# Early combinations moved beside slots, a wider slot rhythm, and an end whose expert units begin at place 10 instead of 16

## Chip, cores and metric

The kernel runs on one core of one Trainium2 chip. The metric is the device time of one execution in microseconds (us); the median of several runs counts.

## What is computed

The input x has 8192 rows of 128 numbers, adj is 8192 x 8192. A graph layer is followed by a mixture of experts; of 16 experts each row takes the two with the highest gate values.

```python
sens = exp(-(1.0 / adj - 1.0) ** 2 / (2.0 * 0.5 * 0.5))
weights = where(adj < 1.0, sens, 0.0)
x = x + weights @ (layernorm(x) @ W + B)

z = layernorm(x)
topk_vals, topk_idx = top_k(z @ gate_w + gate_b, 2)
topk_w = softmax(topk_vals)
h = relu(einsum('bsh,ehf->bsef', z, w1) + b1)
expert_out = einsum('bsef,efh->bseh', h, w2) + b2
moe = sum(topk_w[..., None] * the two chosen rows of expert_out, axis=2)
x = x + (layernorm(z + moe) * gamma + beta)
```

## The kernel before

**Main loop.** The 8192 rows are 16 groups of 512. For each group, adj comes in 16 chunks of 1 MB into a ring of 8 buffers; each chunk is two steps, so there are 32 steps a group and 512 in all. A step turns eight 128 x 128 blocks on TensorE (PE, L1457), ScalarE (ACT) takes the exponential of the turned block (L711), and two steps later PE multiplies it with the messages (L1387, four instructions a step). Ahead of that, a chunk is masked by VectorE (DVE, L856), goes through a logarithm and an exponential on ACT (L699, L704), and is squared by DVE (L862). Each engine has its own queue, written out by hand: what stands behind a waiting instruction on an engine waits with it. Semaphores bind the queues.

**Gate.** Group g's gate is spread over the 32 steps of group g+1 (`gate_slot`): the sum is read out and added to x, normalised (y), turned, multiplied with the gate's weights; the two best experts are found, each row gets a place in its expert's region of a table in HBM, and GpSimd (POOL) scatters the rows there (`scatter`, 8 indirect DMAs of L665). `guess` on POOL (L613, L615) stands before it in POOL's queue.

**Batches.** `BATCHES = (7, 5, 3, 1)`: the groups' rows go through the experts in four batches. When a batch's rows are scattered, DVE builds its table in 17 small steps (`table_slot`): which expert each unit of 128 rows uses (`e_tab`), where the unit's rows lie (`r_tab`), and where each row's result will lie (`row_back`). SyncE (SP) writes zero rows behind each region (`pad`).

**Slots.** The units of the first two batches are done inside the main loop, in pairs. After the steps of `SLOT_STEP` PE takes a slot: the second layer of one pair (L1424), the first layer of the next (L1433), the turn of the one after (L1439). ACT copies and rectifies, DVE adds the bias (`add_pair_bias`, L1162) and waits for ACT before that; the bank that a slot used is free for another three places later when that is done (`bank_free`). The first batch has 38 slots from step 272, the second 30 from step 432, both every second step.

**Early combinations.** For nine of the groups of the first two batches (0 to 8), the results are put together inside the loop. `EARLY_GATE[h]` names the group whose `guess` stands before the gathers of combination h in POOL's queue; `gather_early` fetches two halves of four indirect DMAs each (L626 into `early_back`) into a ring of three halves. `EARLY_AT[h]` is the step at which DVE begins `early_slot`: places 0 and 1 add the two halves to z (L1178), 2 and 3 take the moments, 6 and 7 normalise and add (L1201, L1207). SP loads z (`load_early`, five steps ahead) and stores the result (`store_early`, nine steps behind); z has two buffers, and the load for h waits for the store of h - 2. Before each half or group of gathers POOL issues a carrier, a 1 x 1 product (L601, `carry`), and waits for it before the next.

**The end.** After step 511 a second loop runs over places i. The 62 units of the third and fourth batch go one a place: `load_rows` on SP (L478), `turn_tile`, `hidden` and `output` on PE (L1475, L1484, L1501), `fetch` and `add_bias` on DVE (L1249, L1257), `store_rows` on SP (L524). Unit v is at place `UNIT_AT` + v. The gate of group 15, its table and the last seven combinations (`combine_slot`, from place `starts[g]`) share the places. POOL gathers eight times for each late group (`gather_late`): groups 9 and 10 before the last scatter, 11 after it, and 12 to 15 when the results of their batch are stored (`results_there`).

Of the kernel before, what the change touches and what calls it, by code (L numbers as in the profile page):

```python
# [9 lines left out]
ALU = mybir.AluOpType  # L10
# [9 lines left out]
def gnn_moe_kernel(nc, x, adj, gnn_w, gnn_b, gate_w, gate_b, w1, b1, w2, b2, gamma, beta, out):  # L20
    N, D = x.shape
    E, _, F = w1.shape
# [4 lines left out]
    GROUPS = N // ROWS  # L27
# [4 lines left out]
    PPG = CHUNKS * PAIRS  # L32
    STEPS = GROUPS * PPG
# [11 lines left out]
    BATCHES = (7, 5, 3, 1)  # L45
# [13 lines left out]
    IN_LOOP = 2  # L59
    SLOT_EVERY = 2  # L60
    PAIR_FIRST = [UNIT0[b] // 2 for b in range(IN_LOOP)]
    NP = UNIT0[IN_LOOP] // 2
    NE = 2 * NP
    AT_STEP = [(FIRST[b + 1] + 1) * PPG + 16 for b in range(IN_LOOP)]
    SLOT_STEP = [AT_STEP[b] + SLOT_EVERY * i for b in range(IN_LOOP) for i in range(UNITS[b] // 2 + 2)]
    assert SLOT_STEP == sorted(set(SLOT_STEP)) and SLOT_STEP[-1] <= STEPS - 4

# [29 lines left out]

    EARLY_AT = (369, 378, 400, 409, 431, 440, 463, 503, 509)
    EARLY_GATE = (10, 10, 11, 11, 12, 12, 13, 14, 14)
    EARLY = len(EARLY_AT)  # L100
# [12 lines left out]
    with ctx:  # L113
# [222 lines left out]

        def table_step(b, at):

            m = at - (FIRST[b + 1] * PPG + TABLE_FROM)
            return m if 0 <= m < TABLE_STEPS else -1  # L340

# [4 lines left out]

        UNIT_AT = 16
        ROWS_AT = 7
        COMBINE_LONG = 8
        LATE = range(EARLY, GROUPS)  # L350
        starts = dict(zip(LATE, (20, 31, 52, 66, 76, 86, 96)))
        LAST = starts[GROUPS - 1] + COMBINE_LONG + 2
# [14 lines left out]
        def _(sp):  # L367
# [113 lines left out]
            for s in range(STEPS):  # L481
# [25 lines left out]
                for h in range(EARLY):  # L507
                    if s == EARLY_AT[h] + 9:
                        store_early(h)
                    if s == EARLY_AT[h] - 5:  # L510
                        load_early(h)
# [30 lines left out]
            for i in range(LAST + 2):  # L542
# [7 lines left out]
                if i == 11:  # L550
                    store_y(GROUPS - 1)
                for b in range(len(BATCHES)):
                    for e in pads_at(b, STEPS + i):
                        pad(b, e)
                for g in LATE:
                    if i == starts[g] - 6:
                        load_z(g)
                    if i == starts[g] + COMBINE_LONG + 1:
                        store_out(g)
                for h in range(EARLY):  # L560
                    if STEPS + i == EARLY_AT[h] + 9:
                        store_early(h)
# [6 lines left out]
        def _(pool):  # L569
# [29 lines left out]
            def carry():  # L599

                pool.tensor_tensor(pool_carrier[0:1, 0:1], pool_carrier[0:1, 1:2], pool_carrier[0:1, 2:3],  # L601
                                   ALU.mult).then_inc(carried, 1)
                carries[0] += 1
# [65 lines left out]
            for g in range(GROUPS):  # L669
# [4 lines left out]
                if g == GROUPS - 1:  # L674
                    gather_late(EARLY)
                    gather_late(EARLY + 1)
                scatter(g)
            for g in range(EARLY + 2, GROUPS):
                gather_late(g)

        @block.scalar
        def _(act):
# [138 lines left out]
            for i in range(LAST):  # L821
# [4 lines left out]
                for h in range(EARLY):  # L826
                    if STEPS + i == EARLY_AT[h] + 5:
                        guess_early(h)
                gate_slot(GROUPS - 1, i)
                for g in LATE:  # L830
# [3 lines left out]
        def _(dve):  # L834
# [376 lines left out]
            for g in range(GROUPS):  # L1211
# [7 lines left out]
                for m in range(PPG):  # L1219
# [14 lines left out]
                    else:  # L1234
                        gate_slot(g - 1, m - BEHIND)
                    for b in range(len(BATCHES)):
                        table_slot(b, table_step(b, s))
                    for h in range(EARLY):
# [62 lines left out]
            for i in range(LAST):  # L1301
                if 0 <= i - UNIT_AT - 1 < NT:
                    add_bias(i - UNIT_AT - 1)
                if 0 <= i - UNIT_AT + AHEAD < NT:
                    fetch(i - UNIT_AT + AHEAD)
                gate_slot(GROUPS - 1, i)
                for b in range(len(BATCHES)):
                    table_slot(b, table_step(b, STEPS + i))
                for h in range(EARLY):
# [5 lines left out]
        def _(pe):  # L1315
# [192 lines left out]
            for i in range(UNIT_AT + NT):  # L1508
# [4 lines left out]
                if 0 <= i - UNIT_AT < NT:  # L1513
                    output(i - UNIT_AT)
                gate_slot(GROUPS - 1, i)

# [25 lines left out]
```

## Time and profile before

| | us |
|---|---|
| median of 3 runs | 1734.9 |
| the runs | 1734.76 to 1737.79 |
| the profiled execution | 1742.14 |
| its span, first to last instruction | 1740.4 |

The profile is of one execution. Its times count from the span's start. PE is TensorE's matmul, PEld its weight load, SPq SyncE's queue. In a list of groups a row reads: line, engine, operation, output<-inputs, shapes, count | busy us, mean ns of one | idle time of the engine just before them and what ended it. In a list of waits: engine and what it waited to start <- what ended the wait: us in total, times, longest.

### The profile page before, as it was taken

To read this page: it belongs to the slowest core of one execution; us is meant where nothing else is said; L and a number is where in the kernel's file an instruction comes from. 1 tells how busy PE (TensorE), PEld (TensorE's weight loads), DVE (VectorE), ACT (ScalarE), POOL (GpSimd) and SP (SyncE) were. 2 spreads that over 40 slices of the span, in tenths; PEclk is the share of its full clock that TensorE was granted. 3 is DMA by queue.
4 is the path that set the end of the run, shared out by engine and by line. 5 is a ranking of instruction groups with operands and counts; after the bars stand their busy time and mean duration, and the time that the engine had idled before them with its cause. 6 is when DMAs were issued, how large, how long until landed. Compare 5 with 4: busy or idle time off the path is not lost. (4 is left out here: it accounts for less than half of the span.)

```text
span 1740.4 us, 24861 instructions
## 1 busy us (share of the span) xinstructions
PE 1617.4 (93%) x8336; PEld 1076.5 (62%) x8336; DVE 1499.2 (86%) x2345; ACT 1547.5 (89%) x1487; POOL 554.7 (32%) x353
## 2 busy tenths in 40 slices
PE   4999999999999999989999999989878999999682
PEld 3666666666666666656777776655445777765672
DVE  7999999999999999997777778989798978788856
ACT  5899999999999999999999999989778999997452
POOL 1001040403131313170300303756449450317635
PEclk9999999999999999999999999999899999999896
DMA  9559966766666676777877877767567787874454
GB/s 321 149 166 259 260 205 203 205 203 205 206 203 210 202 210 203 208 204 202 230 223 218 231 221 201 217 184 219 176 185 226 212 245 226 236 204 123 142 153 120
DMA packets 249965, 357.57 MB, mean 205 GB/s; under 512 B 21296, under 2 KB 107312, under 8 KB 249712
## 3 DMA queue, kind: packets, MB, share of 16 engines
q1 hardware_dynamic: 241520, 338.92, 67.2%
q0 software_dynamic: 8320, 17.06, 3.1%
q8 instruction: 69, 1.13, 0.3%
q14 instruction: 56, 0.46, 0.1%
HBM read 322.22 MB, written 35.80 MB: 206 GB/s over the span
## 5 line engine op out<-in xcount | busy, mean ns | idle before, releaser
L1387 PE MATMUL acc<-wT,msg 128*128 128x512 f32 x2048 | 976.6, 600 | 11.0 <-DVE yT L962 8.7
L711 ACT ACTIVATE wT<-tp 128x1024 f32<-128x1024 f32 x512 | 631.9, 1321 | 67.2 <-PE tp L1457 67.1
L1457 PEld LDWEIGHTS tp<-ident,chunk 128*128 128x128 f32 x4096 | 479.8, 142 | 214.5 <-issue 182.7
L862 DVE SCALAR_TENSOR_TENSOR chunk<-chunk 128x2048 f32<-128x2048 f32 x256 | 584.2, 2282 | 27.6 <-ACT chunk L704 27.2
L856 DVE SCALAR_TENSOR_TENSOR chunk<-chunk 128x2048 f32<-128x2048 f32 x256 | 583.5, 2280 | 2.3 <-DMA chunk<-in_adj_dram 2.3
L704 ACT ACTIVATE chunk<-chunk 128x2048 f32<-128x2048 f32 x256 | 566.8, 2214 | 0.1
L1457 PE MATMUL tp<-ident,chunk 128*128 128x128 f32 x4096 | 538.0, 275 | 19.8 <-DVE chunk L862 19.7
L1387 PEld LDWEIGHTS acc<-wT,msg 128*128 128x128 f32 x2048 | 352.0, 192 | 266.4 <-issue 258.3
L699 ACT ACTIVATE chunk<-chunk 128x4096 f32<-128x4096 f32 x118 | 464.4, 3935 | 12.5 <-DVE chunk L856 12.5
L601 POOL TENSOR_TENSOR pool_carrier<-pool_carrier 1x1 f32<-1x1 f32 x41 | 53.4, 1302 | 763.7 <-DVE row_now L1047 710.6
L665 POOL DMA_INDIRECT rows_in<-y,row_now x128 | 227.2, 1775 | 38.1 <-issue 38.1
L626 POOL DMA_INDIRECT early_back<-rows_out,row_back x72 | 132.6, 1841 | 19.6 <-issue 19.6
L613 POOL TENSOR_SCALAR spread<-mv_now 128x4 f32<-128x4 f32 x16 | 32.0, 2003 | 334.1 <-DVE mv_now L875 334.1
L1162 DVE TENSOR_TENSOR pair_out<-tp,blobs 128x128 f32<-128x128 f32 x128 | 31.3, 285 | 97.7 <-ACT pair_hT L724 95.8
L1424 PEld LDWEIGHTS tp<-blobs,pair_hT 128*128 128x128 f32 x512 | 66.9, 192 | 27.8 <-issue 27.3
L724 ACT ACTIVATE pair_hT<-tp,pair_w 128x128 f32<-128x128 f32 x256 | 73.8, 393 | 0.1
L1424 PE MATMUL tp<-blobs,pair_hT 128*128 x512 | 68.1, 276 | 0.0
L1433 PE MATMUL tp<-pair_rT,pair_w 128*128 128x128 f32 x512 | 67.6, 275 | 0.0
L1433 PEld LDWEIGHTS tp<-pair_rT,pair_w 128*128 128x128 f32 x512 | 62.5, 192 | 1.0 <-ACT wT L711 0.5
L626 POOL DMA_INDIRECT chunk<-rows_out,row_back x56 | 55.2, 985 | 16.3 <-issue 16.3
L615 POOL TENSOR_TENSOR rs<-spread,minus_half 128x4 f32<-128x4 f32 x16 | 49.9, 3120 | 1.3
L812 ACT ACTIVATE msg<-tp,chunk 128x128 f32<-128x128 f32 x124 | 38.7, 363 | 12.3 <-PE tp L1484 12.0
(141 smaller groups left out, 866.6 us busy)
## 6 DMA issues: line engine op xcount, KB each, us to landing
chunk<-in_adj_dram SPq DMA_DIRECT2D x256, 1024.0 KB, 5.7
pair_w<-first_layers SPq DMA_DIRECT2D x128, 129.0 KB
pair_in<-rows_in SPq DMA_DIRECT2D x128, 64.0 KB, 4.3
rows_out<-pair_out SPq DMA_DIRECT2D x64, 128.0 KB, 5.8
y_kept<-y SPq DMA_DIRECT2D x16, 256.0 KB
rows_in<-zeros SPq DMA_DIRECT2D x64, 64.0 KB
chunk<-rows_in SPq DMA_DIRECT2D x62, 64.0 KB, 1.9
rows_out<-chunk SPq DMA_DIRECT2D x30, 128.0 KB, 1.9
```

Source lines behind the costliest of these rows:

```text
L626: pool.indirect_dma_start(to, None, rows_out[b], bass.IndirectOffsetOnAxis(row_back[:, g, kb:kb + 1].bitcast(U32), 0)).then_inc(there, 16)
L665: pool.indirect_dma_start(rows_in, bass.IndirectOffsetOnAxis(row_now[:, k, b:b + 1].bitcast(U32), 0), y[:, b, :], None).then_inc(scattered ...
L699: act.activation(two, two, ACT.Ln, bias=TINY).then_inc(logged, 2)
L704: act.activation(slot(c), slot(c), ACT.Exp, scale=-1.0).then_inc(inverted, 1)
L711: act.activation(wT[:, s % WSLOTS, :], tp[place(s) % TSLOTS][:, :], ACT.Exp, scale=-2.0).then_inc(weighted, 1)
L724: ins = act.activation(pair_hT[:, i * P:(i + 1) * P], hid[:, i * P:(i + 1) * P], ACT.Relu, bias=pair_w[:, p % 2, h, F + t:F + t + 1])
L856: dve.scalar_tensor_tensor(out=slot(c), in0=slot(c), scalar=1.0, in1=slot(c), op0=ALU.is_lt, op1=ALU.mult).then_inc(masked, 1)
L862: dve.scalar_tensor_tensor(out=slot(c), in0=slot(c), scalar=2.0, in1=slot(c), op0=ALU.subtract, op1=ALU.mult).then_inc(squared, 1)
L1387: ins = pe.matmul(acc[:, :], msg[:, n, :], wT[:, (g * PPG + m) % WSLOTS, k * ROWS:(k + 1) * ROWS], start=(n == 0), stop=(n == 2 * PPG - 1))
L1424: ins = pe.matmul(results[:, h * D:(h + 1) * D], pair_hT[:, (h * FT + t) * P:(h * FT + t + 1) * P], second_layer(2 * p + h, t), start=(t = ...
L1433: ins = pe.matmul(hid[:, i * P:(i + 1) * P], pair_w[:, p % 2, h, t * P:(t + 1) * P], pair_rT[:, h * P:(h + 1) * P], start=True, stop=True)
L1457: ins = pe.transpose(tp[place(s) % TSLOTS][:, t * ROWS + b * P:t * ROWS + (b + 1) * P], chunk[:, c % RING, b, j:j + P], ident[:, :])
```

## The change

- The first batch's slots come every third step, the second's still every second.
- The early combinations begin at steps 404, 434, 439, 444, 462, 467, 472, 503 and 509, with other gates; z is loaded two steps ahead and stored eight behind.
- POOL's carrier is a semaphore increment without an instruction of the engine.
- The third batch's table takes two of its 17 slots a step. The units begin at place 10, their first rows are loaded at place 4. The last gate's places from 14 on go two at a time; the last table and its pads follow it at once; the late combinations have other starts.
- Only group 9 is gathered before the last scatter.

```diff
-    SLOT_EVERY = 2
+    SLOT_EVERY = (3, 2)
-    SLOT_STEP = [AT_STEP[b] + SLOT_EVERY * i for b in range(IN_LOOP) for i in range(UNITS[b] // 2 + 2)]
+    SLOT_STEP = [AT_STEP[b] + SLOT_EVERY[b] * i for b in range(IN_LOOP) for i in range(UNITS[b] // 2 + 2)]
...
-    EARLY_AT = (369, 378, 400, 409, 431, 440, 463, 503, 509)
-    EARLY_GATE = (10, 10, 11, 11, 12, 12, 13, 14, 14)
+    EARLY_AT = (404, 434, 439, 444, 462, 467, 472, 503, 509)
+    EARLY_GATE = (11, 12, 12, 12, 13, 13, 13, 14, 14)
...
-        def table_step(b, at):
-
-            m = at - (FIRST[b + 1] * PPG + TABLE_FROM)
-            return m if 0 <= m < TABLE_STEPS else -1
+        def table_slots(b, at):
+
+            n = at - (FIRST[b + 1] * PPG + TABLE_FROM)
+            each = 2 if b == len(BATCHES) - 2 else 1
+            return [m for m in range(each * n, each * (n + 1)) if 0 <= m < TABLE_STEPS]
...
-        UNIT_AT = 16
-        ROWS_AT = 7
+        UNIT_AT = 10
+
+        def gate_place(m):
+
+            return m if m < 14 else 14 + (m - 14) // 2
+
+        def table_place(b, i):
+
+            if b < len(BATCHES) - 1:
+                return table_slots(b, STEPS + i)
+            return [m for m in range(TABLE_STEPS) if gate_place(25) + 1 + m // 2 == i]
+
+        PADS_PLACE = gate_place(25) + 3
+        ROWS_AT = 4
...
-        starts = dict(zip(LATE, (20, 31, 52, 66, 76, 86, 96)))
+        starts = dict(zip(LATE, (16, 38, 47, 68, 76, 84, 92)))
...
-                    if s == EARLY_AT[h] + 9:
+                    if s == EARLY_AT[h] + 8:
                         store_early(h)
-                    if s == EARLY_AT[h] - 5:
+                    if s == EARLY_AT[h] - 2:
                         load_early(h)
...
-                pool.tensor_tensor(pool_carrier[0:1, 0:1], pool_carrier[0:1, 1:2], pool_carrier[0:1, 2:3],
-                                   ALU.mult).then_inc(carried, 1)
+                pool.sem_inc(carried, 1)
...
                     gather_late(EARLY)
-                    gather_late(EARLY + 1)
                 scatter(g)
-            for g in range(EARLY + 2, GROUPS):
+            for g in range(EARLY + 1, GROUPS):
                 gather_late(g)
```

On DVE, ACT and PE the loop over places calls `gate_slot(GROUPS - 1, m)` for every m with `gate_place(m) == i`, and DVE `table_slot(b, m)` for every m of `table_place(b, i)`; SP writes the last batch's pads from `PADS_PLACE` on, four a place.

## Rows read from the trace of the kernel before

**Rows 1.** Busy time, share of the span and instructions of each engine.
```profile
PE 1617.4 (93%) x8336; PEld 1076.5 (62%) x8336; DVE 1499.2 (86%) x2345; ACT 1547.5 (89%) x1487; POOL 554.7 (32%) x353
```
**Rows 2.** Stretch and length, busy us of PE, PEld, DVE, ACT, POOL, clock, DMA.
```profile
315.40:401.60 86.20, 86.18 (x404) 52.81 (x403) 79.62 (x85) 86.20 (x59) 20.76 (x12) 1.00 0.70 204
...
884.50:972.80 88.30, 88.01 (x521) 64.06 (x519) 64.20 (x88) 81.36 (x104) 15.10 (x9) 1.00 0.79 224
```
**Rows 3.** Stretches by L1387 alone: length, PE busy (count), PEld, granted clock, DMA.
```profile
315.40:401.60 86.20, 61.12 (x128) 21.79 (x128) 1.00 0.70 204
746.30:796.90 50.60, 30.66 (x65) 11.20 (x64) 0.97 0.69 200
884.50:972.80 88.30, 45.19 (x97) 16.39 (x96) 1.00 0.79 224
1083.20:1333.30 250.10, 156.07 (x320) 56.17 (x320) 0.95 0.70 203
1333.30:1370.20 36.90, 16.82 (x33) 6.00 (x32) 0.91 0.67 198
1370.20:1458.40 88.20, 45.25 (x96) 16.38 (x96) 1.00 0.83 236
```
**Rows 4.** PE's waits from 1083.2 to 1370.2 us: total, times, longest.
```profile
PE tp L1457 <- DVE chunk L862: 18.8, 5, 7.6
PE acc L1387 <- DVE yT L962: 6.9, 1, 6.9
...
PE acc L1387 <- ACT wT L711: 2.3, 1, 2.3
```
**Rows 5.** DVE's waits in the same stretch, for the gathered rows.
```profile
DVE early_z L1178 <- DMA early_back<-rows_out,row_back: 14.5, 2, 8.7
DVE early_z L1178 <- issue: 7.4, 1, 7.4
```
**Rows 6.** DVE's waits from 884.5 to 972.8 us, beside slots.
```profile
DVE pair_out L1162 <- ACT pair_hT L724: 21.4, 11, 2.5
```
**Rows 7.** Groups of instructions, whole span: an early combination's larger parts on DVE.
```profile
L1178 DVE SCALAR_TENSOR_TENSOR early_z<-early_back,share,early_z 128x128 f32<-128x128 f32 x72 | 20.5, 346 | 30.4 <-DMA early_back<-rows_out,row_back 21.9 <-issue 7.4 <-DVE picked L1039 0.2
...
L1201 DVE SCALAR_TENSOR_TENSOR early_z<-early_z,early_mv,gamma_bc 128x128 f32<-128x128 f32 x36 | 10.3, 347 | 0.3
L1207 DVE SCALAR_TENSOR_TENSOR early_z<-early_z,early_rs,xs 128x128 f32<-128x128 f32 x36 | 10.2, 345 | 0.1
...
L868 DVE BATCH_NORM_STATS2 stats<-early_z 128x6 f32<-128x128 f32 x36 | 7.9, 281 | 1.3
```
**Rows 8.** One instruction of the first batch's table, and of the second's.
```profile
L1097 DVE TENSOR_TENSOR work<-units_to,unit_no 1x1152 f32<-1x1152 f32 x1 | 1.3, 1340 | 0.0
...
L1097 DVE TENSOR_TENSOR work<-units_to,unit_no 1x896 f32<-1x896 f32 x1 | 1.1, 1074 | 0.0
```
**Rows 9.** POOL's groups from 1083.2 to 1370.2 us: early gathers and carrier.
```profile
L626 POOL DMA_INDIRECT early_back<-rows_out,row_back x48 | 95.5, 1990 | 13.0 <-issue 13.0
...
L601 POOL TENSOR_TENSOR pool_carrier<-pool_carrier 1x1 f32<-1x1 f32 x14 | 24.7, 1761 | 41.4 <-DVE row_now L1047 40.5 <-DVEq L1176 0.7
```
**Rows 10.** DMA issues of the early combinations: count, KB each, median us to landing.
```profile
early_z<-y_kept SPq DMA_DIRECT2D x9, 256.0 KB, 6.5
out_dram<-early_z SPq DMA_DIRECT2D x9, 256.0 KB, 3.5
...
early_back<-rows_out,row_back POOLq DMA_INDIRECT x72, 4.2
```
**Rows 11.** Timelines of SP, DVE and POOL at the end: start us, us, instruction, [idle].
```profile
1619.27 5.91 SPq L478 DMA_DIRECT2D chunk<-rows_in  x11
...
1627.94 0.29 DVE L1257 TENSOR_TENSOR chunk<-tp,blobs 128x128 f32<-128x128 f32 x1 [2.25 <-PE tp L1501]
...
1686.49 0.18 POOL L601 TENSOR_TENSOR pool_carrier<-pool_carrier 1x1 f32<-1x1 f32 x1 [25.25 <-DMA rows_out<-chunk]
...
1727.58 0.94 POOL L626 DMA_INDIRECT chunk<-rows_out,row_back  x1 [0.30 <-issue]
```

More of the change, by code:

```diff
@@ L551, in _ @@
                     store_y(GROUPS - 1)
-                for b in range(len(BATCHES)):
+                for b in range(len(BATCHES) - 1):
                     for e in pads_at(b, STEPS + i):
                         pad(b, e)
+                if PADS_PLACE <= i < PADS_PLACE + E // PADS_AT_ONCE:
+                    for e in range(PADS_AT_ONCE * (i - PADS_PLACE), PADS_AT_ONCE * (i - PADS_PLACE + 1)):
+                        pad(len(BATCHES) - 1, e)
                 for g in LATE:
@@ L560, in _ @@
                 for h in range(EARLY):
-                    if STEPS + i == EARLY_AT[h] + 9:
+                    if STEPS + i == EARLY_AT[h] + 8:
                         store_early(h)
@@ L828, in _ @@
                         guess_early(h)
-                gate_slot(GROUPS - 1, i)
+                for m in range(PPG):
+                    if gate_place(m) == i:
+                        gate_slot(GROUPS - 1, m)
                 for g in LATE:
@@ L1235, in _ @@
                         gate_slot(g - 1, m - BEHIND)
-                    for b in range(len(BATCHES)):
-                        table_slot(b, table_step(b, s))
+                    for b in range(len(BATCHES) - 1):
+                        for t in table_slots(b, s):
+                            table_slot(b, t)
                     for h in range(EARLY):
@@ L1305, in _ @@
                     fetch(i - UNIT_AT + AHEAD)
-                gate_slot(GROUPS - 1, i)
+                for m in range(PPG):
+                    if gate_place(m) == i:
+                        gate_slot(GROUPS - 1, m)
                 for b in range(len(BATCHES)):
-                    table_slot(b, table_step(b, STEPS + i))
+                    for m in table_place(b, i):
+                        table_slot(b, m)
                 for h in range(EARLY):
@@ L1514, in _ @@
                     output(i - UNIT_AT)
-                gate_slot(GROUPS - 1, i)
+                for m in range(PPG):
+                    if gate_place(m) == i:
+                        gate_slot(GROUPS - 1, m)
 _INS = ['x', 'adj', 'L0_gnn_W', 'L0_gnn_B', 'L0_ffn_gate_w', 'L0_ffn_gate_b', 'L0_ffn_w1', 'L0_ffn_b1',
```

## Prediction

> **What bounds the kernel now.** I read the busy shares first, then stretches of the main loop by number of products, then who waits there, and last the timeline of the end. TensorE is busy 93% of the span and VectorE and ScalarE close to 90% [rows 1]: three engines near their limits, so a stage must be read alone. A quiet stretch without slots holds 128 products of L1387, 32 steps, in 86.2 us, that is 2.69 us a step, with PE busy throughout and DVE 79.62 of it; a quiet stretch with a slot every second step holds 24 steps in 88.3 us, 3.68 a step, PE busy 88.01 and DVE only 64.20 [rows 2, 3]. So in both PE sets the pace, but without slots DVE has some 0.2 us a step to spare (86.20 less 79.62, over 32), and beside slots 0.89: there it waits 21.4 us in 24 steps for the hidden layer [rows 6]. A slot costs (88.3 - 24 x 2.69)/12, about 2.0 us of PE, wherever it stands.
>
> The loss lies between 1083 and 1370 us. There 80 steps took 250.1 us, where the quiet pace gives 215.5, and the 8 after them (33 products, one across the edge) 36.9, where the slot pace gives 29.4 [rows 3]: 34.6 + 7.5, about 42 us. PE's own waits show 28.0 of it (18.8 for the squared chunk, 6.9 for DVE's copy of the accumulator, 2.3 for ScalarE's weights) [rows 4]. Part of the rest is the clock: PE had it in full in the quiet stretches and was granted 0.95 and 0.91 here, after those pauses [rows 3]. Behind PE's waits stands DVE, which itself waits 14.5 + 7.4 us in L1178 for rows that GpSimd gathers [rows 5], and which has the early combinations and the second batch's table to do where it has no room. One combination is 20.5 + 10.3 + 10.2 + 7.9 us over nine [rows 7], 5.4 us; with its moments, refinement and links I take 6.5.
>
> The end is a chain of its own. GpSimd waits 25.25 us for the last store of the third batch, starts the first of 32 gathers after 1686.49 and issues the last at 1727.58; it ends at 1728.5, and the last combination and store need 11.9 us more to the end of the span at 1740.4 [rows 11].
>
> **The change, part by part.**
>
> Slots of the first batch every third step. 38 slots at 2.0 us stay 38 slots at 2.0 us; they end at step 383 instead of 346. Taken as 0. Bounds: 1 us better (the steps 347 to 383, where DVE had hardly room, now have slots) and 3 worse (0.08 a slot for another rhythm of the banks, which no row shows).
>
> Early combinations moved. Before, those at 369, 378, 400, 409 and 431 stand away from slots or just at their start; 440 and 463 stand beside them. After, only 404 stands away; 434, 439, 444 and 462, 467, 472 stand beside the second batch's slots; 503 and 509 stay. All 42 us go, and this comes back:
> - The table of the second batch, steps 410 to 426, stays. The first batch's table, alone in its place, had 16 steps in 50.6 us where the pace gives 43.1 [rows 3]: 7.5 us. The second table is smaller, 1.07 against 1.34 us in its like instruction [rows 8], ratio 0.8: 6.0 us.
> - The combination at 404: the single pause behind that at 378 was 2.3 us [rows 4], so 2.3; bounds 0, and 6.5 if none of it finds room ahead of the table. Together 8, between 6 and 12.5.
> - Six combinations beside slots. A single one there cost nothing: 24 steps in 88.2 us with most of the combination of step 440 in them, against 88.3 without [rows 3]. Three in a row, 18 steps from the first to the last of the work, need 19.5 us, and the slots leave 18 x 0.89 = 16: 3.5 us too much, twice, 7 us. Bounds: 0, since the second batch has pauses before and after each trio, and 39, if nothing of it is hidden.
> - Waits for the gathers. The first step of a combination now stands 13 and 9 steps after the gate that opens its gathers, with slot steps among them, and the gathers have lost the carrier instruction, 1.8 us a time in this stretch [rows 9]. So the 21.9 us of waits [rows 5] should go. But three halves of a buffer serve six halves of a trio, so half the gathers run between the combinations. A gather takes 1.99 us here [rows 9]: four and their gaps of 0.3 make 9.2 us, plus 4.2 to land [rows 10], 13 us, against five steps or 18 us. I take 2 us for both trios; bounds 0 and 14, a wait like the three of before (21.9/3, 7 us) once in each trio.
> - SyncE. The load of z now comes 2 steps ahead, not 5, and the store 8 behind, not 9. For 444 and 472 load and store fall on the same step and use the same half, so SyncE stands until DVE is done and the store has landed, 3.5 us; then the load needs 6.5 [rows 10]. Queued behind it are chunk loads, which no DVE row waits for now, and loads of pairs. I charge nothing beyond the 2 us above; if that cover fails, one step, 3.7 us, twice, which lies within the bound of 14.
>
> Loop: 42 - (8 + 7 + 2) = 25 us gained.
>
> The GpSimd carrier becomes a bare semaphore increment. On the chain of the end it saves about 0.3 us for each of four groups, 1 us; elsewhere it is in the gathers above.
>
> The third batch's table at two slots a step, its units from place 10, gate places two at a time from 14, pads and the last table earlier. Today the first row load is issued at 1619.27, the first result added at 1627.94, and GpSimd goes on at 1686.49 [rows 11]: 39 units in 58.6 us, 1.5 us a place. Six places sooner are 9 us. From them I take 3: the gate of the last group, which lay ahead of the units, now shares DVE with them, and DVE is the busy one there. With the carrier, 7 us. Bounds: 1 (the carrier alone, where row loads and pads on SyncE's one queue keep the units back) and 12 (nothing taken off, and two places' worth more because combinations 10 and 11 start later beside the units). The 32 gathers after them stay in their order and set the end as before.
>
> The sum: 25 + 7 = 32 us. The profiled span would go from 1740.4 to 1708; that execution took 1742.1 us in all, 7.2 above the median of the runs, so I carry the difference over to the median: 1734.9 - 32, about **1703**.
>
> **A rule weighed.** Gathers are 1.99 us each in the busy stretch and 0.94 at the end [rows 9, 11], so they stretch when DVE is full. The Trainium skill, SBUF — State Buffer, section Who interferes with whom, says that GpSimd shares a port pair with DVE, and that a DVE instruction with two SBUF inputs blocks GpSimd's reads; the rows fit. It speaks against this change, which gathers beside a denser DVE; what it would cost is the second rival.
>
> **The rivals.**
> 1. All is hidden: the trios cost nothing, the 404 neither, and the end gives its 12: 42 - 6 + 12 = 48, 1687. For it: single ones cost nothing. Against: the sum of 19.5 against 16.
> 2. Gathers late beside slots: 14 us of waits instead of 2, that is 20 us gained, 1715. For it: the first buffers of a gate took until 7.4 to 8.7 us past need before [rows 5]. Against: the longer way to the need.
> 3. The end gives only the carrier's 1 us, because SyncE's pads and row loads collide: 26, 1709.
> 4. The change moves the loss and no more: the trios and their waits cost some 33 and the end gives little; within 3 us of 1735.
> 5. **Slower**: DVE cannot use its idle time beside slots, because each slot's bank is freed by DVE's addition, so every late DVE instruction holds PE's next slot. Then six combinations cost 39 and their waits 14: 42 - 8 - 53 + 7 = -12, 1747. It decides from 41 us of new loss beside slots. Against: 88.2 against 88.3 [rows 3].
>
> **How the numbers follow.** Forecast 0.52 (1695 to 1712 by itself), rival 1 0.16, rival 2 0.14, rival 3 0.10, rival 4 0.03, rival 5 0.05. About 0.2% (3.5 us) is what a measurement here can tell from no change. Faster: 0.92, the same 0.03, slower 0.05. The range reaches to rivals 1 and 2, 1687 to 1718, and leaves out 4, 5 and the far ends of 1 and 2, less than 0.2.
>
> **What would show it.** Right: no DVE wait for gathered rows over 1 us before step 500, the pace of 2.69 from the last slot of the first batch to step 404, one loss of about 8 us around the table, small PE waits for L862 or for the bank around steps 438 to 446 and 470 to 474, the last gather ending some 32 us sooner. Wrong: PE waits over 15 us between steps 432 and 490, DVE waits on early rows there, chunk loads that DVE waits for after 442 or 470, or units of the third batch that start sooner but end at the old distance from the loop's end.

## The result, and the profile after

| | us |
|---|---|
| after: median of 4 runs (1718.34 to 1721.07) | 1719.5 |
| before, measured beside it: median | 1735.3 |
| ratio, 95% interval | 0.9907 (0.989 to 0.9924) |
| span of the profiled execution after | 1716.8 |
| of that: to the last product of the main loop, and behind it | 1588.8 + 128.0 |
| the same for the profile that the prediction read | 1608.6 + 131.8 |

The change is faster by 0.93%, 15.8 us. The forecast was 1703 with a range of 1687 to 1718, so half of the 32 us came and the range was missed by 1.5.

The busy shares of after answer [rows 1]: the work is the same, but for POOL's 41 carriers (312 instructions in place of 353).

```profile
PE 1613.3 (94%) x8336; PEld 1075.5 (63%) x8336; DVE 1500.3 (87%) x2345; ACT 1545.8 (90%) x1487; POOL 523.8 (31%) x312
```

In the changed kernel the products of the main loop stand in L1407, the square of a chunk in L878, its mask in L872, an early combination's first part in L1194. Three stretches of after by L1407 alone follow, steps 400 to 431, 432 to 459 and 460 to 491 (columns as in [rows 3]).

```profile
1213.40:1305.60 92.20, 61.79 (x128) 22.13 (x128) 0.98 0.75 222
1305.60:1416.90 111.30, 52.78 (x112) 19.11 (x112) 0.97 0.79 233
1416.90:1537.80 120.90, 60.31 (x128) 21.84 (x128) 0.99 0.77 223
```

And the waits of PE and of DVE in them, which answer [rows 4, 5] (engine, line, what ended the wait: us, times, longest).

```profile
PE misc L1392 <- DVE above L1043: 8.6, 2, 5.3
PE acc L1407 <- DVE yT L978: 3.8, 1, 3.8
PE tp L1444 <- issue: 2.2, 2, 1.9
...
DVE early_z L1194 <- DMA early_back<-rows_out,row_back: 4.4, 2, 3.7
```

PE hardly waits for squared chunks any more (0.5 us in these stretches), and DVE's waits for gathered rows fell from 21.9 to 4.4 us here, though one of 3.7 is left where the forecast had none over 1 us. Another wait took their place: L1392, the product that ranks a group's rows in the gate's place 19, waits for the counts that DVE makes in L1043. It stood in no term of the sum.

### The profile page after: what moved, and what is told of

It is laid out like the page before. It is cut to its first block and busy times, and to the rows that moved or that the text cites. A ratio compares the mean times of both kernels' runs of the same rounds, so it can differ in the third digit from the quotient of the medians.

```text
span 1716.8 us, 24839 instructions
## 1 busy us (share of the span) xinstructions
PE 1613.3 (94%) x8336; PEld 1075.5 (63%) x8336; DVE 1500.3 (87%) x2345; ACT 1545.8 (90%) x1487; POOL 523.8 (31%) x312
## 5 line engine op out<-in xcount | busy, mean ns | idle before, releaser
L1407 PE MATMUL acc<-wT,msg 128*128 128x512 f32 x2048 | 973.2, 598 | 5.6 <-DVE yT L978 5.6
L878 DVE SCALAR_TENSOR_TENSOR chunk<-chunk 128x2048 f32<-128x2048 f32 x256 | 584.7, 2284 | 27.7 <-ACT chunk L718 27.3
L872 DVE SCALAR_TENSOR_TENSOR chunk<-chunk 128x2048 f32<-128x2048 f32 x256 | 583.5, 2280 | 2.2 <-DMA chunk<-in_adj_dram 2.2
L718 ACT ACTIVATE chunk<-chunk 128x2048 f32<-128x2048 f32 x256 | 567.9, 2218 | 0.1
L1407 PEld LDWEIGHTS acc<-wT,msg 128*128 128x128 f32 x2048 | 350.7, 191 | 260.1 <-issue 254.0
L680 POOL DMA_INDIRECT rows_in<-y,row_now x128 | 237.0, 1852 | 739.9 <-issue 687.7
L641 POOL DMA_INDIRECT early_back<-rows_out,row_back x72 | 147.3, 2046 | 62.7 <-issue 36.5
L732 ACT ACTIVATE pair_rT<-tp 128x256 f32<-128x256 f32 x64 | 25.4, 397 | 30.6 <-PE tp L1459 30.5
L707 ACT ACTIVATE chunk<-chunk 128x2048 f32<-128x2048 f32 x20 | 38.2, 1912 | 12.8 <-DVE chunk L872 12.8
## 6 DMA issues: line engine op xcount, KB each, us to landing
rows_out<-pair_out SPq DMA_DIRECT2D x64, 128.0 KB, 6.3
rows_out<-chunk SPq DMA_DIRECT2D x30, 128.0 KB
```

Of the source, the lines that this page charges most:

```text
L641: pool.indirect_dma_start(to, None, rows_out[b], bass.IndirectOffsetOnAxis(row_back[:, g, kb:kb + 1].bitcast(U32), 0)).then_inc(there, 16)
L680: pool.indirect_dma_start(rows_in, bass.IndirectOffsetOnAxis(row_now[:, k, b:b + 1].bitcast(U32), 0), y[:, b, :], None).then_inc(scattered ...
L718: act.activation(slot(c), slot(c), ACT.Exp, scale=-1.0).then_inc(inverted, 1)
L872: dve.scalar_tensor_tensor(out=slot(c), in0=slot(c), scalar=1.0, in1=slot(c), op0=ALU.is_lt, op1=ALU.mult).then_inc(masked, 1)
L878: dve.scalar_tensor_tensor(out=slot(c), in0=slot(c), scalar=2.0, in1=slot(c), op0=ALU.subtract, op1=ALU.mult).then_inc(squared, 1)
L1407: ins = pe.matmul(acc[:, :], msg[:, n, :], wT[:, (g * PPG + m) % WSLOTS, k * ROWS:(k + 1) * ROWS], start=(n == 0), stop=(n == 2 * PPG - 1))
```

## The experiments

Times are medians; each ratio is against runs of the kernel before on the same chip. Where a table or a text names a step's length, it is the time from the last product of the step before to its own last product. "The end" is what lies behind the loop's last product.

### Was the first profile a usual one?

The kernel before, unchanged.

> The kernel before, unchanged, profiled once more. Theory P: the profiled execution that the prediction read (span 1740.4 us, 7 us above the median of its runs) was one with longer pauses than most, and a second profile shows a span near 1734 and a loss near 35 us, not 42, between steps 352 and 440. Rival: profiling itself costs the 7 us, and the second profile shows 1740 and 42 again.

1736.3, span 1734.5 = 1602.2 + 132.4. The loop ended 6.4 us sooner than in the execution that the prediction read. Its waits for gathered rows over the whole span, where [rows 5] has 21.9 + 7.4:

```profile
DVE early_z L1178 <- DMA early_back<-rows_out,row_back: 13.0, 2, 7.3
DVE early_z L1178 <- issue: 8.3, 1, 8.3
```

Step 404 alone took 13.0 us in the first profile and 2.6 here. So one of the three long waits of [rows 5] is not there in every execution. Two kernels of below with the same loop, tail_part and lean_before, also took 2.6 at this step. The same three stretches (steps 400 to 431, 432 to 459, 460 to 491) in this kernel, which has fewer combinations in the last two:

```profile
1227.10:1326.40 99.30, 62.12 (x128) 22.48 (x128) 0.95 0.73 213
1326.40:1436.70 110.30, 54.49 (x113) 19.63 (x112) 0.97 0.77 224
1436.70:1551.10 114.40, 60.31 (x129) 21.82 (x128) 1.00 0.76 218
```

### Which part brings what?

loop_part is the kernel before with the rhythm and the early combinations of the change alone:

```diff
-    SLOT_EVERY = 2
+    SLOT_EVERY = (3, 2)
...
-    EARLY_AT = (369, 378, 400, 409, 431, 440, 463, 503, 509)
-    EARLY_GATE = (10, 10, 11, 11, 12, 12, 13, 14, 14)
+    EARLY_AT = (404, 434, 439, 444, 462, 467, 472, 503, 509)
+    EARLY_GATE = (11, 12, 12, 12, 13, 13, 13, 14, 14)
...
-                    if s == EARLY_AT[h] + 9:
+                    if s == EARLY_AT[h] + 8:
...
-                    if s == EARLY_AT[h] - 5:
+                    if s == EARLY_AT[h] - 2:
```

> Only the edits of the main loop: slots of the first batch every third step, the early combinations at their new steps, z loaded two steps ahead and stored eight behind. Theory A (the parts add, and the loop has most of the gain): about 12 us under the kernel before, near 1723. Rival C (the carrier is what made the gathers late, so moving the combinations alone helps little): 1729 to 1733.

1721.3 (1720.9 to 1721.8), ratio 0.9903 (0.9876 to 0.9929): within the noise the whole of the change.

carrier_part is the kernel before with the carrier alone:

```diff
-                pool.tensor_tensor(pool_carrier[0:1, 0:1], pool_carrier[0:1, 1:2], pool_carrier[0:1, 2:3],
-                                   ALU.mult).then_inc(carried, 1)
+                pool.sem_inc(carried, 1)
```

> Only the carrier becomes a bare semaphore increment. Theory A: 1.9 us, what the 32 gathers of the end lost from one trace to the other (42.0 to 40.1), and little in the loop, near 1732. Rival C: the gathers of the early combinations come in time with it, and 8 us or more go, 1727 or less.

1731.1, ratio 0.996 (0.9942 to 0.9978), with the loop's end at 1598.8 and 132.5 behind it. The gain lies in the loop, not in the end where the sum had it: DVE waited 13.3 + 3.5 us for gathered rows instead of 13.0 + 8.3. The moved combinations remove most of these waits anyhow (4.9 us are left before step 500 in loop_part), so this part does not add to loop_part.

tail_part is the changed kernel with the diffs of both kernels above reversed; the third batch's table, the units at place 10, gate places, pads and starts stay as in the change.

> Only the end: table of the third batch at two slots a step, units from place 10, gate places two at a time, new starts; the carrier and the loop as before. Theory A (VectorE has the same work to do before the third batch is through, so six places sooner are only some 3 us): near 1732. Rival: the 6 us of the prediction, 1729.

1735.8, ratio 0.9999 (0.9985 to 1.0013), 1603.1 + 131.4. By itself the new end gives nothing that this measurement shows.

rhythm_two is the changed kernel with slots of both batches every second step.

```diff
-    SLOT_EVERY = (3, 2)
+    SLOT_EVERY = (2, 2)
```

> The changed kernel with the first batch's slots every second step again. The prediction took the rhythm as 0, for a slot is 2.0 us of PE wherever it stands: the same as the changed kernel within 2 us, 1718 to 1721. Rival: the wider rhythm costs PE pauses of its own (a wait of 1 to 2 us for the gate's counts at steps 310, 334 and 374 in the trace), and the narrow one is 4 us faster or more; or it gives idle time to VectorE in steps 347 to 383, and the narrow one is 2 to 4 us slower.

1719.05 (1717.7 to 1720.4), ratio 0.9893 (0.9868 to 0.9919), loop's end at 1588.2 against 1588.8. A slot costs PE the same at either rhythm.

### What do the trios cost, and why?

Four kernels change only the places of the combinations, or their gates.

```diff
 trio_later:   EARLY_AT = (404, 438, 443, 448, 470, 475, 480, 503, 509)
 trio_spread:  EARLY_AT = (404, 434, 443, 452, 462, 471, 480, 503, 509)
 gather_ahead: EARLY_GATE = (11, 11, 12, 12, 13, 13, 13, 14, 14)
 all_beside:   EARLY_AT = (439, 446, 453, 462, 471, 477, 484, 503, 509)
               EARLY_GATE = (12, 12, 12, 13, 13, 13, 13, 14, 14)
```

> The changed kernel with its two trios four and eight steps later (438, 443, 448 and 470, 475, 480), as dense as before, but behind the gate's place 19 in VectorE's queue (steps 437 and 469). Theory Q (the trios lose because they stand in the queue ahead of the counts that PE's rank product of steps 438 and 470 waits for): the waits of 5.4 and 3.2 us there go, 6 to 10 us under the changed kernel, 1710 to 1713. Rival D (three in a row are more than the idle time beside slots, wherever they stand): the loss moves to other steps, 1717 to 1721.

> The changed kernel with the same first steps of the trios, 434 and 462, but nine steps apart instead of five (434, 443, 452 and 462, 471, 480). Theory D (density): nearly all of the 16 us of new loss beside slots goes, 1706 to 1709. Theory Q (queue ahead of the gate's counts): only a second combination ahead of step 469 goes away, and the one of step 434 still stands ahead of 437, 4 to 6 us gained, 1713 to 1716.

> The changed kernel with one edit: the gathers of the combination at 434 stand behind the gate before in GpSimd's queue, one group sooner, so its rows are there long before. Theory Q (queue ahead of the gate's counts): the wait of 3.7 us for the rows goes, the step that PE lost 7.7 us at (13.0 us long) still loses 3 to 5. Rival G (the late gathers are what made the first trio lose): the step falls to its usual 5.4.

> The changed kernel with all seven combinations of the first batch beside slots, six to nine steps apart and none in the three steps ahead of the gate's place 19 (439, 446, 453, 462, 471, 477, 484), none at 404. By both theories the best: the table alone is left, 10 to 14 us under the changed kernel, 1705 to 1709. If seven combinations (45 us of VectorE) are more than 53 steps beside slots have (47 us), 1712 or more.

| | median | ratio (95%) | steps 400-431 | 432-459 | 460-491 | step 437 | step 469 |
|---|---|---|---|---|---|---|---|
| after | 1719.5 | 0.9907 (0.989 to 0.9924) | 92.2 | 111.3 | 120.9 | 13.0 | 9.7 |
| gather_ahead | 1712.2 (one run) | | 92.2 | 105.0 | 119.9 | 6.3 | 8.3 |
| trio_later | 1709.6 | 0.9836 (0.9805 to 0.9867) | 93.0 | 104.8 | 117.4 | 6.3 | 5.4 |
| trio_spread | 1711.7 | 0.9847 (0.9816 to 0.9878) | 92.2 | 108.5 | 114.8 | 12.3 | 5.8 |
| all_beside | 1704.6 | 0.9814 (0.9782 to 0.9846) | 87.6 | 103.1 | 116.0 | 6.3 | 5.8 |

The stretches of all_beside, seven combinations beside slots and none away from them, show the clock at 1.00 throughout; PE's longest wait in them is 1.9 us.

```profile
1211.90:1299.50 87.60, 60.34 (x129) 21.82 (x128) 1.00 0.76 223
1299.50:1402.60 103.10, 52.73 (x113) 19.09 (x112) 1.00 0.85 250
1402.60:1518.60 116.00, 60.35 (x129) 21.82 (x128) 1.00 0.83 241
```

So seven combinations beside slots cost little if they stand six to nine steps apart: 116.0 with four of them in the last stretch, against 114.4 with one in before_again. Against all_beside, after's trios cost 111.3 - 103.1 = 8.2 and 120.9 - 116.0 = 4.9 us. The two losses have two causes.

*The first trio: rows gathered late.* The timeline of after (start, us, engine, line, [idle before and what ended it]) shows DVE waiting for the second half of the combination of step 434, and PE's rank product 8 us later.

```profile
1318.69 1.14 DVE L1194 SCALAR_TENSOR_TENSOR early_z<-early_back,share,early_z 128x128 f32<-128x128 f32 x4 [3.71 <-DMA early_back<-rows_out,row_back]
...
1326.35 0.57 DVE L1043 TENSOR_TENSOR above<-above,both 128x16 bf16<-128x16 bf16 x3
...
1326.97 0.25 PE L1392 MATMUL misc<-both,before 128*128 128x80 bf16 x1 [5.35 <-DVE above L1043]
```

POOL's and DVE's timelines of after show why they are late. The gate that opens these gathers comes at step 421, 13 steps ahead, but slots begin only at step 432. In the steps without slots DVE runs the mask and the square of the chunks, L872 and L878, nearly back to back, and two of the first four gathers end 0.9 us behind the starts of the two DVE instructions below them, the copy of an accumulator and the addition to the logits:

```profile
1291.56 6.80 POOL L641 DMA_INDIRECT early_back<-rows_out,row_back  x1 [0.30 <-issue]
1298.66 7.50 POOL L641 DMA_INDIRECT early_back<-rows_out,row_back  x1 [0.30 <-issue]
```
```profile
1297.45 0.68 DVE L1005 COPY yT<-misc 128x512 f32<-128x512 f32 x1
1305.26 0.22 DVE L1014 TENSOR_TENSOR logits<-misc,gb_bc 128x64 f32<-128x64 f32 x1
```

The four took 18.9 us (1287.22 to 1306.16), where the sum had 9.2.

gather_ahead lets the combination of 434 gather one group sooner. Its step 437 falls from 13.0 to 6.3, and in its whole span one wait for early rows is left, at step 503, where the second batch's last results are awaited in every kernel:

```profile
DVE early_z L1194 <- DMA early_back<-rows_out,row_back: 6.1, 1, 6.1
```

It gives 111.3 - 105.0 = 6.3 us of the 8.2, in the one execution there is.

*The second trio: nothing is late, but DVE's queue is in order.* No wait for rows stands there. What DVE does ahead of the counts is this, in after's timeline:

```profile
1446.35 1.14 DVE L1217 SCALAR_TENSOR_TENSOR early_z<-early_z,early_mv,gamma_bc 128x128 f32<-128x128 f32 x4
1447.62 1.14 DVE L1194 SCALAR_TENSOR_TENSOR early_z<-early_back,share,early_z 128x128 f32<-128x128 f32 x4
1448.67 0.48 DVE L1178 TENSOR_TENSOR pair_out<-tp,blobs 128x128 f32<-128x128 f32 x2
1449.07 2.29 DVE L878 SCALAR_TENSOR_TENSOR chunk<-chunk 128x2048 f32<-128x2048 f32 x1
1451.27 0.22 DVE L1039 TENSOR_TENSOR both<-hot 128x64 bf16<-128x64 f32 x1
...
1451.62 0.57 DVE L1043 TENSOR_TENSOR above<-above,both 128x16 bf16<-128x16 bf16 x3
...
1452.24 0.25 PE L1392 MATMUL misc<-both,before 128*128 128x80 bf16 x1 [3.20 <-DVE above L1043]
```

Parts of two combinations (those of 462 and 467 overlap) stand between one gate place and the next; PE's rank product waits for three instructions of 0.2 us that stand behind them. trio_later puts the trios behind that place of the gate, without an earlier gather: step 469 falls to its usual 5.4, the stretch from 120.9 to 117.4, and what is left of the wait is small. In the first trio it ends the late rows as well, so only the second shows the order.

```profile
PE misc L1392 <- DVE above L1043: 1.5, 2, 1.2
```

trio_spread leaves step 437 at 12.3 (its first combination still gathers late) and takes the second trio's loss away whole, 114.8. Its 1711.7 lies between what was expected by density alone and by the queue's order alone; late rows in the first trio and the order in the second fit it.

all_beside_b is all_beside again, on another chip.

> The kernel with all seven combinations beside slots once more, for the comparison on the same chip: 0.9814 of the kernel before, 1702 to 1707.

1704.4 (1703.9 to 1705.7), ratio 0.9809 (0.9784 to 0.9835): the same.

### What holds the end up?

The units of the third batch begin six places sooner. The timelines of SP, DVE and POOL in after, which answer [rows 11]: zero rows, first row load, first result, first and last of the last gathers.

```profile
1589.71 3.42 SPq L424 DMA_DIRECT2D rows_in<-zeros  x7
1595.53 5.91 SPq L491 DMA_DIRECT2D chunk<-rows_in  x11
...
1602.82 0.29 DVE L1274 TENSOR_TENSOR chunk<-tp,blobs 128x128 f32<-128x128 f32 x1
...
1664.37 0.94 POOL L641 DMA_INDIRECT chunk<-rows_out,row_back  x1 [15.47 <-DMA rows_out<-chunk]
...
1703.51 0.94 POOL L641 DMA_INDIRECT chunk<-rows_out,row_back  x1 [0.30 <-issue]
```

Counted from the loop's last product, the first row load went from 10.7 to 6.7 us, the first result is added (its end) at 14.3 instead of 19.7 (before_again), but the 20th at 46.4 against 45.9 and the 39th at 70.8 against 74.3. The lead of 5.4 is gone by the 20th. The experiments ask what takes it.

table_once: the table of the third batch takes one slot a step in the loop, the rest three a place behind it.

```diff
-            each = 2 if b == len(BATCHES) - 2 else 1
-            return [m for m in range(each * n, each * (n + 1)) if 0 <= m < TABLE_STEPS]
+            if b == len(BATCHES) - 2 and at >= STEPS:
+                k = STEPS - (FIRST[b + 1] * PPG + TABLE_FROM)
+                return [m for m in range(k + 3 * (n - k), k + 3 * (n - k) + 3) if m < TABLE_STEPS]
+            return [n] if 0 <= n < TABLE_STEPS else []
```

> The changed kernel with the third batch's table at one slot a step inside the loop, as before, and three a place behind it. Theory T (in the changed kernel the table's seven slots ahead of the loop's end keep VectorE from reading the last accumulator in time, 2.9 us of PE at the start of the end, and the last gate with it): 2 to 3 us under the changed kernel, near 1717. Rival: the units' own start is later by as much, and it is the same within 1 us.

1723.1 (1721.9 to 1724.1), ratio 0.992 (0.989 to 0.995): rather slower than after, though the intervals overlap, and not faster as expected. The loop ends at the same time, 1588.7, and 132.0 lie behind it, with the 39th result at 74.8: the table's work only moved behind the loop's end.

pads_one is all_beside with one zero transfer a place in place of four.

```diff
-                if PADS_PLACE <= i < PADS_PLACE + E // PADS_AT_ONCE:
-                    for e in range(PADS_AT_ONCE * (i - PADS_PLACE), PADS_AT_ONCE * (i - PADS_PLACE + 1)):
-                        pad(len(BATCHES) - 1, e)
+                if PADS_PLACE <= i < PADS_PLACE + E:
+                    pad(len(BATCHES) - 1, i - PADS_PLACE)
```

> The kernel with all seven combinations beside slots, and the last batch's 16 pads one a place on SyncE instead of four. Theory S (pads hold up SyncE's stores and row loads, and VectorE's idle time at the end, 15.6 us before the 39th result, comes partly from there): 1 to 3 us under all_beside_b. Rival V (VectorE's 56 us of work before the 39th result set its time): the same within 1 us.

1706.5 (1705.6 to 1709.3), ratio 0.9817 (0.9791 to 0.9842), the 39th result at 76.9: 2.0 slower than all_beside_b on the same chip, where this result is at 72.0. Spread out, the same 16 issues seem to hold up more places. That left open whether their number matters at all.

lean_after and lean_before take work off DVE: in the changed kernel and in the one before, the copy of a unit's first layer takes 32 of 258 columns and the addition of its bias 32 of 128, but for the first units of the ring.

```diff
+                wide = 258 if v < SLOTS else 32
-                dve.tensor_copy(slots[v % SLOTS], layers[:, bass.ds(experts[NE + v], 1), :].rearrange("p a f -> p (a f)")).then_inc(slot_full, 1)
+                dve.tensor_copy(slots[v % SLOTS][:, 0:wide], layers[:, bass.ds(experts[NE + v], 1), 0:wide].rearrange("p a f -> p (a f)")).then_inc(slot_full, 1)
...
+                wide = D if q < RO else 32
-                dve.tensor_tensor(ro[q % RO][:, half * D:(half + 1) * D], o_bank[v % O_BANKS],
-                                  blobs[:, bass.ds(experts[NE + v], 1), B2:B2 + D].rearrange("p a d -> p (a d)"),
+                dve.tensor_tensor(ro[q % RO][:, half * D:half * D + wide], o_bank[v % O_BANKS][:, 0:wide],
+                                  blobs[:, bass.ds(experts[NE + v], 1), B2:B2 + wide].rearrange("p a d -> p (a d)"),
```

> The changed kernel; from the 11th unit of the third batch on, VectorE's copy of a unit's first layer (L1266) takes 32 of 258 columns, and its addition of the bias (L1274) from the fifth pair on 32 of 128, so results of the last two batches are not the reference's. These copies are 0.2 to 0.3 us each in the timeline of the end and the additions 0.28; 29 copies and about 31 additions before the 39th result, each perhaps 0.1 us shorter: 6 us less work for VectorE. Theory D, VectorE's work paces the end: the 39th result, now 70.8 us after the loop's last product, comes 4 to 6 us sooner, and the time falls from 1719.5 to about 1714. Rival L, the units' own chain (row loads on SyncE, turn, copy, first layer, rectify, second layer) paces them: VectorE only waits longer, 1718 to 1719.5.

> The kernel before with the same two narrowed instructions (results of the last two batches are not the reference's), units from place 16. Theory D: the 39th result, now 74.3 us after the loop's last product, comes 4 to 6 us sooner; and since VectorE then holds the earlier units less, the six places show: the ends of the two narrowed kernels differ by more than the 3 to 4 us of the full ones (128.0 against 132.4). Time about 1730. Rival L: 1734 to 1736, and the ends differ as before.

1716.8 (1716.4 to 1718.7), ratio 0.9882 (0.9861 to 0.9904), and 1735.9 (1731.6 to 1742.7), ratio 0.9993 (0.9977 to 1.0009). The stretch from the loop's last product to the 39th result, columns as in [rows 2], first in after and in before_again:

```profile
1588.80:1659.60 70.80, 53.37 (x387) 48.90 (x386) 54.86 (x253) 38.25 (x135) 34.44 (x35) 0.88 0.57 159
```
```profile
1602.20:1676.50 74.30, 52.85 (x386) 48.48 (x386) 55.68 (x255) 37.65 (x134) 35.24 (x39) 0.89 0.55 151
```

and then in lean_after and lean_before:

```profile
1590.30:1658.90 68.60, 51.68 (x386) 47.62 (x386) 48.09 (x252) 37.77 (x135) 33.87 (x35) 0.90 0.59 164
```
```profile
1601.90:1676.40 74.50, 53.96 (x387) 50.49 (x386) 49.52 (x256) 37.66 (x135) 34.99 (x39) 0.82 0.54 151
```

DVE's work, the fourth figure, fell by 6.8 and 6.2 us; the result came 2.2 sooner and 0.2 later. By these profiles, one of each, DVE holds the units up for a third of the work that fell away after the change and for none before; the rest it waits longer for something else. The granted clock of lean_before was lower than that of before_again, 0.82 against 0.89, which may hide a part of its gain.

zeros_early takes the other suspect away. The changed kernel's SP timeline behind the last table:

```profile
1624.05 1.93 SPq L424 DMA_DIRECT2D rows_in<-zeros  x4
1626.16 0.35 SPq L491 DMA_DIRECT2D chunk<-rows_in  x1
1626.70 1.88 SPq L424 DMA_DIRECT2D rows_in<-zeros  x4
1628.63 0.42 SPq L537 DMA_DIRECT2D rows_out<-chunk  x1
1629.24 0.35 SPq L491 DMA_DIRECT2D chunk<-rows_in  x1
1629.78 1.90 SPq L424 DMA_DIRECT2D rows_in<-zeros  x4
1631.86 0.35 SPq L491 DMA_DIRECT2D chunk<-rows_in  x1
1632.40 1.88 SPq L424 DMA_DIRECT2D rows_in<-zeros  x4
```

For 10.2 us SP issues without a pause, 7.6 of them zero rows, and three row loads get through. zeros_early fills the last batch's regions with zeros whole, at steps 300 to 330, and drops these 16 issues; zeros_early_beside is the same on all_beside.

```diff
+                if 300 <= s < 300 + 2 * E and s % 2 == 0:
+                    e, last = (s - 300) // 2, len(BATCHES) - 1
+                    at = BASE[last] + e * REGION[last]
+                    sp.dma_start(rows_in[at:at + REGION[last], :].rearrange("(a p) d -> p a d", p=P),
+                                 zeros[:, :].unsqueeze(1).to_broadcast([P, REGION[last] // P, D])).then_inc(zeroed, 16)
...
-                if PADS_PLACE <= i < PADS_PLACE + E // PADS_AT_ONCE:
-                    for e in range(PADS_AT_ONCE * (i - PADS_PLACE), PADS_AT_ONCE * (i - PADS_PLACE + 1)):
-                        pad(len(BATCHES) - 1, e)
...
+                    pool.wait_ge(zeroed, E * 16)
                 scatter(g)
```

> The changed kernel, but the last batch's regions are filled with zeros whole, by 16 transfers of SyncE at steps 300 to 330 of the loop (5.2 MB in all), and the 16 short zero transfers behind the last table fall away. Theory Q, SyncE's queue paces the units around the last table: the four bursts of 1.9 us fall away there, the 39th result comes 2 to 4 us sooner than 70.8 us after the loop's last product, and the time falls from 1719.5 to 1716 or 1717. Rival L2, the units' own chain of row load, turn, layers and result has the pace there and the bursts lie beside it: 0, 1719 to 1720. A third: the 5.2 MB disturb the chunks' loads in the loop: up to 3 us slower than 1719.5, seen at steps 300 to 331, which take 108.7 us by the pace of a slot every third step.

> The same edit on the version with all seven combinations beside slots (1704.5). Theory Q: 1701 to 1702.5, the 39th result 2 to 4 us sooner than 72.2 us after the loop's last product. Rival L2: 1704 to 1705. The third as above: up to 1707.5.

1715.95 (1712.9 to 1717.9), ratio 0.9879 (0.9863 to 0.9896), and 1702.5 (1701.4 to 1704.1), ratio 0.9808 (0.9792 to 0.9824). The same stretch in zeros_early:

```profile
1591.80:1659.10 67.30, 51.82 (x386) 47.97 (x386) 54.49 (x252) 38.10 (x135) 34.23 (x35) 0.90 0.55 151
```

With DVE's work unchanged the 39th result comes 3.5 us sooner (3.0 in zeros_early_beside, 69.2 against 72.2), and the end is 124.4 instead of 128.0 (127.2 instead of 130.4). So SP's queue holds the units up there. Steps 300 to 331, where the 5.2 MB were put, took 108.7 us with and without. The loops of both kernels ended later by 3.0 and 1.7 us, but behind these steps, and lean_after, without the transfers, ended 1.5 later too: whether they cost anything there stays open. The medians' own differences, 3.5 and 2.1, have overlapping intervals; the profiles' stretches are what shows it: all_beside and all_beside_b agree in theirs (72.2 and 72.0), and no other kernel but lean_after comes under 70.4. zeros_early_beside is the fastest kernel of this study, 33 us under the one before.

## Why the prediction was half right, and which of its steps failed

Its sum was 25 us from the loop and 7 from the end. Measured: the loop's last product came 13.4 us sooner (1602.2 to 1588.8, two usual executions), and the end is about 2 shorter: eight profiles with the new end have 127.8 to 131.4, mean 129.9, four with the old one 130.4 to 132.5, mean 131.8. The two ranges overlap, so the 2 us are an estimate. Why after itself, with 128.0, is at the lower edge, and tail_part at the upper, stays open.

**"All 42 us go": the base, 9 of the missing 16.** The 42 were read from an execution of 1742.1 us, 7.2 over the median, and "I carry the difference over to the median" took over pauses that the median does not have. In before_again steps 352 to 491 take 1551.1 - 1083.4 = 467.7 us. Without loss they are 215.5 for 80 quiet steps [rows 3] and 103.1 + 116.0 beside slots (all_beside), 434.6. The loss to be won was 33. Of the 9, 6.6 are the difference of the two executions over these steps (474.3 against 467.7); tail_part and lean_before, with the loop of before, have 467.7 and 466.9, so the first was the unusual one. The other 2.4 are another yardstick: the 42 stopped at step 439.

**What comes back, 17 forecast, 19 measured.** Steps 400 to 431 in after: 92.2 against the quiet 86.2, 6.0 for the table with the combination at 404, where the sum had 8. all_beside, with the table alone, takes 87.6 there, so of the 6.0 the combination has 4.6 and the table 1.4, where the prediction had 2.3 and 6.0: two misses that nearly cancel. The trios: 7 for too dense a work and 2 for gathers, 9 in all; measured 8.2 + 4.9 = 13.1. gather_ahead puts 6.3 of them on late rows, and trio_later, as dense as after but behind the gate's place, puts 3.5 of the second trio (120.9 to 117.4) on the order of DVE's queue. About 3 are left, 1.7 and 1.4 that trio_later has above all_beside; only they can stand for dense work.

So the term that failed is "waits for the gathers", 2 where 6.3 came, within its bounds of 0 and 14; rival 2 had the late rows. The premise that failed is the lead of "13 and 9 steps" with "slot steps among them": eleven of the first trio's 13 steps have no slots. The second trio has its 9 steps beside slots, and nothing is late there. POOL's early gathers from 1180 to 1540 us in after took 2.15 us in the mean, longer than the 1.99 of [rows 9], but not because DVE was denser: it was busy 0.90 of the time there and 0.91 in the stretch of [rows 9].

```profile
L641 POOL DMA_INDIRECT early_back<-rows_out,row_back x56 | 120.2, 2147 | 31.4 <-issue 31.1 <-DVEq L1200 0.3
```

What counts is what DVE does when a gather begins. Of the 72 early gathers of after, 39 begin while DVE runs L872 or L878, and these take 1.80 to 7.51 us, 2.90 in the mean; the other 33 take 0.94 to 1.09, but for one of 3.42. The rule weighed (the Trainium skill, SBUF — State Buffer, Who interferes with whom) agrees: both instructions read a chunk in SBUF as both of their inputs. That it is the port and not something else beside them, no run here shows.

The 7 for dense work has about the right size by luck, 3.5 and 3, for half of it came another way than the sum's: DVE's idle time summed over 18 steps, 19.5 against 16, does not show which instruction stands ahead of which. all_beside has one combination more beside the slots and is the fastest of the four. By these runs the larger part is whether two combinations overlap ahead of a short instruction that PE waits for.

**"Six places sooner are 9 us. From them I take 3": the end, 5 of the missing 16.** The 1.5 us a place of [rows 11] was taken as the price of a place that falls away. It holds what shares the places too: DVE's gate, table and copies (54.9 us of 70.8 after, 55.7 of 74.3 before) and SP's zero rows, and these came along. Rival 3 named SP's pads and row loads; zeros_early shows 3.5 us for the zero rows, lean_after about 2 for a part of DVE's work. Whether that is all that holds the units up stays open. The sign was named as well: units that start sooner but end at the old distance stand in the last sentence of the prediction.

**Carrier.** 1 us at the end was wrong, no gain is seen there; it took 4.9 off the kernel before, in the loop, and next to nothing beside the moved combinations.

**Right.** Slots cost the same wherever they stand (rhythm_two; 1062.8 against 1083.4 at the end of step 351 with 11 slots fewer are 1.9 us a slot, where the sum had 2.0). Rival 5, slower, fell: DVE can use its time beside slots. Combinations that stand apart beside slots cost little.

The account: of 32 forecast, 9 were never there, 2 more came back in the loop, 5 did not come at the end; 16 are left, and 15.8 were measured. That it comes out so closely is in part luck: of the 16 the loop has 14 by this account and 13.4 as measured, and the end's 2 is an estimate.

## What to carry to other kernels

Before a loss is booked as a gain, look whether the profiled execution stands at the median; what it has above it is probably part of that loss, and a second profile settles it. Work moved to an engine's idle time is placed by its neighbours in the queue, not by the mean idle time: ask which short instruction behind it another engine waits for, and keep the pieces apart. A lead counted in steps is worth what the engines do in those very steps. A place that is taken out of a schedule saves only what stood in that place alone; work that shares it, on every queue, can come along, as it did here.

## What the hardware showed that was not expected

- Two executions of the same kernel lay 6.4 us apart at the loop's end: step 404 took 10.4 us more in the first (13.0 against 2.6), and steps 384 to 399 before it 4.0 less (45.7 against 49.7).
- A gather on POOL that begins while DVE runs a mask or square of a chunk (2.28 us each) ends only behind it, and behind the next one too if that follows at once: up to 7.51 us, where others take 0.94.
- A product of 1 x 1 on POOL, only there to raise a semaphore, cost the kernel before 4.9 us by the medians, in its loop, where gathers are late; a bare increment does its work.
- An issue of 64 KB on SP's queue takes about 0.47 us (1.88 for four), and without 16 of them a stage's 39th result came 3.5 us sooner; 5.2 MB of zeros written at steps 300 to 330, with the DMA engines 0.92 busy there instead of 0.75, did not lengthen these steps by 0.1 us.
